# Attention layer on eight cores: bf16-split scores against fp32 row-strip scores, with masks copied in by ScalarE, VectorE block transposes, split feed-forward weights and an order per engine

## The chip, the cores and the metric

The kernel runs on the 8 cores of one Trainium2 chip. Each core takes 2 of the 16 batches and all the weights; the cores exchange nothing. The metric is the device time of the slowest core in microseconds (us). The engines of a core are TensorE (PE, matmuls; its weight loads are shown as PEld), VectorE (DVE), ScalarE (ACT), GpSimd (POOL) and SyncE (SP), which issues the loads and stores.

## What is computed

One decoder layer in fp32 with B = 16 batches, T = 112 target rows, S = 375 context rows, C = 256 columns and H = 16 heads of 16 columns:

```python
x = _layernorm(tgt, ln1_g, ln1_b)
q, k, v = (_heads(t) for t in jnp.split(x @ sa_wqkv, 3, axis=-1))
wei = jnp.einsum('bhtd,bhsd->bhts', q, k) * scale        # scale = C ** -0.5
wei = jnp.where(causal and not padded, wei, NEG_INF); wei = softmax(wei)
result = tgt + _merge(jnp.einsum('bhts,bhsd->bhtd', wei, v)) @ sa_wproj + sa_bproj
xq = _layernorm(result, ln2_g, ln2_b); xs = _layernorm(src, ln2_g, ln2_b)
k2, v2 = (_heads(t) for t in jnp.split(xs @ ed_wkv, 2, axis=-1)); q2 = _heads(xq @ ed_wq)
wei2 = softmax(jnp.einsum('bhtd,bhjd->bhtj', q2, k2) * scale)
result = result + _merge(jnp.einsum('bhtj,bhjd->bhtd', wei2, v2)) @ ed_wproj + ed_bproj
h = relu(_layernorm(tgt, ln3_g, ln3_b) @ ff_w1 + ff_b1)
result = result + (h @ ff_w2 + ff_b2)
```

## The kernel before

Each core works through four attention units: self-attention of its batches 0 and 1 (u = 0, 1), then cross-attention of the same (u = 2, 3). The feed-forward part reads the input alone and fills gaps. The program is one hand-written list, `program_steps()`, that every engine walks in the same order, each picking its own steps; engines meet by semaphores.

- **Start.** SP loads x, both contexts (`src1`, `src0`), then `vecs` (the gains and offsets of the norms), then weights. DVE takes row statistics (`stats1`, `stats_s`; L503, L507), POOL adds epsilon and takes the power (L401, L403), DVE normalises (L515). PE transposes (`xT`, L654); ACT scales into `xT1` (L448) and DVE into `xT3` (L568). `keep` steps are matmuls on ones.
- **Scores.** Queries and keys (`qk1`, `k2`, `q2`; L633) are split into three bf16 parts each: ACT copies (L454, L459), DVE subtracts (L577, L583), POOL for `k2` (L422). Six DMAs per tile (`slots`, L371 on SP and L412 on POOL) stack six products of parts along 96 partitions, in `q1st`, `k1st`, `q2st`, `k2st`. One bf16 matmul of 96 rows is then a head's score.
- **Softmax.** A first pass makes scores only for the row maximum (`max`: mask matmul L720, scores L724 or L726 into `mxb`, DVE's reduction L589 for four heads of 112 or L592 for one of 375). `maxT` transposes the maxima (L741), splits them in two bf16 rows and writes them by DMA as rows 96 and 97 of the query stack (L375, L416). A second pass (`score`: mask L758, L762 into `scb`) makes scores with the keys in the partitions and the maximum taken off; ACT takes the exponential (L479).
- **Weighting.** `pv` (L784) multiplies the probabilities by values with a column of ones, four heads in four column strips of `pvb`. ACT copies (`ot`, L486), PE transposes back (L791), DVE divides (L601, L606), PE transposes again (L796), ACT copies (L492), PE projects (`o3`, L803), DVE adds to `tb` (L620) or to `ostage` (L623), which SP stores (L379).
- **Feed-forward.** `ff1` gives eight tiles `hT` (ACT, L462), `ff2` four partial sums per batch that DVE adds to `tb` (L614). `wf1` and `wf2` are one load of 1 MB each.

What carries the stacked score is this pair of choices:

```python
K_PART = (0, 1, 2, 0, 1, 0)
Q_PART = (0, 0, 0, 1, 1, 2)
```

## Time and profile before

| | us |
|---|---|
| median of 3 runs | 126.93 (126.69 to 127.17) |
| span of the profiled execution, slowest core | 126.2 |
| spans of the 8 cores in it | 123.2 to 126.2 |
| busy in that span: PE, DVE, ACT, POOL | 92.6, 51.8, 42.0, 25.2 |
| chain that ended last: PE, DMA, issue | 49%, 29%, 6% |

The page gives the profiled execution by its span, from the first to the last instruction on its slowest core; what lies around the span is not in it. Busy is time in which an engine executes, whatever waits for it. The chain is followed back from the last instruction, at each step to what released it. The granted clock of PE is given in tenths of full speed (2.4 GHz); five is the lower level, 1.2 GHz. A PE busy time is modelled at the end of each matmul, and an fp32 matmul has two records.

### The profile page before, as it was taken

What the parts mean: (1) busy time and instruction counts of PE and PEld (TensorE: products, weight loads), DVE (VectorE), ACT (ScalarE), POOL (GpSimd) and SP (SyncE); (2) the same over time, 40 slices, a digit from 0 to 9 for tenths busy, and PEclk for the clock granted to TensorE, in tenths of its full rate; (3) what the DMA queues carried; (4) which work ended last, traced back from release to release, by engine and by line L of the source; (5) the groups of instructions that cost most, each with busy time, mean ns of one, the idle gap of its engine ahead of it and who ended that gap; (6) DMA issues with size and microseconds to landing.
All of it is one profiled execution on the core that took longest, in us unless ns stands there. A gap on an engine that the chain in (4) does not pass through costs nothing.

```text
span 126.2 us, 2470 instructions; the slowest of 8 cores (123.2 to 126.2 us)
## 1 busy us (share of the span) xinstructions
PE 92.6 (73%) x700; PEld 64.4 (51%) x700; DVE 51.8 (41%) x145; ACT 42.0 (33%) x103; POOL 25.2 (20%) x51
## 2 busy tenths in 40 slices
PE   4926039789019999997878079897089999999870
PEld 1314038465019776675564058664067666786550
DVE  5332272652003465325413045877035775240321
ACT  0000242653104148644623003421013165868310
POOL 3803030330000149207332005240001010100000
PEclk9995555899855599999999756999955999999999
DMA  2389951099997000000999700899700000030011
GB/s 61 91 178 232 344 219 47 14 157 128 127 243 293 6 4 1 6 0 3 153 121 124 82 0 0 146 144 117 72 0 1 5 0 1 8 84 5 0 36 39
DMA packets 7556, 10.39 MB, mean 82 GB/s; under 512 B 2634, under 2 KB 5880, under 8 KB 7288
## 3 DMA queue, kind: packets, MB, share of 16 engines
q1 hardware_dynamic: 6536, 8.71, 34.9%
q0 software_dynamic: 1008, 1.54, 9.1%
q8 instruction: 6, 0.10, 0.4%
q14 instruction: 6, 0.05, 0.2%
HBM read 5.55 MB, written 0.23 MB: 46 GB/s over the span
## 4 chain that ended last, share of the span: by engine, by line
PE 49%; DMA 29%; issue 6%; SPq 5%; DVE 5%; ACT 2%; POOL 1%; DVEq 0%; ACTq 0%; POOLq 0%
PE misc L633 19%; DMA q2st<-parts_stack_q 12%; DMA vecs<-by_dim 10%; PE scb L762 7%; PE pvb L784 7%; DMA q1st<-parts_stack_q 7%; PE mxb L726 5%; SPq L371 4%; PE misc L803 2%; PE mxb L720 2%; PE mxb L724 2%; PE scb L758 1%; SPq L367 1%; PE misc L678 1%; PE misc L791 1%
## 5 line engine op out<-in xcount | busy, mean ns | idle before, releaser
L592 DVE TENSOR_REDUCE negm<-mxb 112x1 f32<-112x375 f32 x32 | 16.5, 543 | 15.8 <-PE mxb L726 15.6
L479 ACT ACTIVATE prob<-scb 125x448 f32<-125x448 f32 (+1 forms) x32 | 16.7, 542 | 17.4 <-PE scb L762 16.8
L726 PE MATMUL mxb<-k2st,q2st 96*112 96x375 bf16 x32 | 11.4, 385 | 9.6 <-DMA q2st<-parts_stack_q 8.9
L726 PEld LDWEIGHTS mxb<-k2st,q2st 96*112 96x112 bf16 x32 | 4.8, 152 | 13.2 <-issue 12.5
L784 PE MATMUL pvb<-prob,v 125*17 125x112 f32 (+1 forms) x256 | 10.8, 263 | 0.2 <-issue 0.2
L633 PE MATMUL misc<-wf_sb,hT 128*112 128x256 f32 x32 | 10.3, 452 | 0.2 <-issue 0.2
L762 PE MATMUL scb<-q2st,k2st 98*125 98x112 bf16 x96 | 10.1, 236 | 0.0
L762 PEld LDWEIGHTS scb<-q2st,k2st 98*125 98x125 bf16 x96 | 8.7, 149 | 2.5 <-issue 2.0
L633 PE MATMUL misc<-xT,wqk_sb 128*128 128x224 f32 x16 | 6.0, 564 | 5.3 <-DVE xT L568 5.3
L633 PE MATMUL misc<-xT,wf_sb 128*128 128x224 f32 x32 | 7.9, 370 | 1.6 <-ACT aT L492 0.6
L589 DVE TENSOR_REDUCE negm<-mxb 112x4 f32<-112x448 f32 x8 | 4.9, 616 | 9.9 <-PE mxb L724 9.8
L633 PEld LDWEIGHTS misc<-xT,wqk_sb 128*128 128x128 f32 x16 | 4.8, 320 | 6.5 <-issue 6.2
L633 PE MATMUL misc<-wv_sb,xsT 128*125 128x256 f32 x24 | 7.9, 462 | 0.1
L720 PE MATMUL mxb<-identb,maskt 112*112 112x448 bf16 x8 | 3.8, 479 | 5.6 <-DMA q1st<-parts_stack_q 5.6
L633 PEld LDWEIGHTS misc<-wf_sb,hT 128*112 128x112 f32 x32 | 6.3, 209 | 1.7 <-issue 0.7
L633 PEld LDWEIGHTS misc<-xT,wf_sb 128*128 128x128 f32 x32 | 5.4, 189 | 3.3 <-issue 3.3
L468 ACT ACTIVATE v<-misc 125x256 f32<-125x256 f32 x6 | 2.3, 383 | 13.9 <-PE misc L633 12.3
L416 POOL DMA_DIRECT2D q2st<-mparts x4 | 2.1, 514 | 24.4 <-ACT mparts L471 24.4
L614 DVE TENSOR_TENSOR tb<-misc,tb 112x256 f32<-112x256 f32 x8 | 3.4, 425 | 7.9 <-PE misc L633 7.9
L784 PEld LDWEIGHTS pvb<-prob,v 125*17 125x17 f32 (+1 forms) x256 | 4.8, 96 | 3.0 <-issue 1.9
L448 ACT ACT_TABLE_LOAD x1 | 1.3, 1283 | 15.0 <-DMA vecs<-by_dim 15.0
L638 PE MATMUL mxb<-warm 128*128 128x512 bf16 x12 | 4.9, 590 | 1.9 <-DVE warm L519 1.9
(98 smaller groups left out, 151.0 us busy)
## 6 DMA issues: line engine op xcount, KB each, us to landing
wf_sb<-wf SPq DMA_DIRECT2D x2, 1024.0 KB, 11.5
k2st<-parts_stack_k SPq DMA_DIRECT2D x8, 188.0 KB, 8.5
k2st<-parts_stack_k POOLq DMA_DIRECT2D x4, 188.0 KB, 7.0
xs<-src SPq DMA_DIRECT2D x2, 375.0 KB
wqk_sb<-wqk SPq DMA_DIRECT2D x1, 512.0 KB, 10.3
wv_sb<-wv SPq DMA_DIRECT2D x2, 256.0 KB, 9.5
k1st<-parts_stack_k SPq DMA_DIRECT2D x4, 112.0 KB, 5.1
q1st<-parts_stack_q SPq DMA_DIRECT2D x4, 112.0 KB, 7.9
```

Source lines behind the costliest of these rows:

```text
L371: sp.dma_start(rows, part).then_inc(s_st[s], 16)
L479: A(prob[0:rows, n % PROB_SLOTS, :], scb[n % SCORE_BANKS][0:rows, 0:GH * T], ACT.Exp, scale=SCALE).then_inc(s_ex, 1)
L589: V.tensor_reduce(negm[:, u, i * GH:(i + 1) * GH], mx[0:T, 0:GH * T].rearrange("p (h s) -> p h s", h=GH), axis=AX_X, op=ALU.max, negate=Tr ...
L592: V.tensor_reduce(negm[:, u, i:i + 1], mx[0:T, 0:S], axis=AX_X, op=ALU.max, negate=True).then_inc(s_mx, 1)
L614: V.tensor_tensor(tb[:, b, :], bank[0:T, 0:C], tb[:, b, :], ALU.add).then_inc(s_read["dve"], 1)
L633: i = M(dst, lhs(k), rhs(k), start=(k == 0), stop=(k == n - 1))
L638: M(mxb[0][:, :], warm[:, 0:P], warm[:, :], start=True, stop=True)
L720: mm = M(mx[0:T, 0:GH * T].rearrange("p (h s) -> p h s", h=GH), maskt[:, u, :], identb[0:T, :].unsqueeze(1).broadcast_to([T, GH, T]), star ...
L724: mm = M(mx[0:T, j * T:(j + 1) * T], queries(u, rows, h), keys(u, rows, h), start=False, stop=(j == GH - 1))
L726: mm = M(mx[0:T, 0:S], queries(u, rows, first), keys(u, rows, first), start=True, stop=True)
L762: mm = M(sc[0:n, j * T:(j + 1) * T], keys(u, rows, h)[:, c * n:(c + 1) * n], queries(u, rows, h), start=(u >= BG), stop=(u >= BG or j == G ...
L784: mm = M(pvb[m][32 * j:32 * j + VW, g % KT * T:(g % KT + 1) * T], vals, prob[0:n, slot, j * T:(j + 1) * T], start=(c == 0), stop=(c == chu ...
```

## The change

The queries, keys and scores stay in fp32; parts, stacks and the DMAs that made them are gone.

- **Four-strip scores.** A tile of 128 columns (m = 0, 1) holds eight heads, so each strip of 32 partitions (j = 0 to 3) holds two. DVE multiplies the queries by `parity`, once with the odd heads zeroed and once with the even (`q1z`, `q2z`), so that a contraction over one strip's 32 rows gives one head. Each strip writes its own bank of a set of four PSUM banks, `xb`. That one set serves all score steps, called quads: `max1`, `sc1`, `max2`, `sc2`. It is freed in pairs of banks (`pair_free`). A quad of `max2` is four heads against 375 keys; a quad of `sc2` (three per batch, `REGIONS`) is 16 of the 48 pieces of head and context third.
- **Masks and maxima.** For self-attention ACT copies the mask into a pair of banks (`pre`: 112x2x448) and the matmuls add to it. The maxima go as two bf16 parts (`nm`) through PE into `nmT`, whose rows, two to a strip, a bf16 matmul with ones adds to the scores ahead of the products. No DMA is left in this path.
- **Pairs.** DVE's maxima and ACT's exponentials each read two banks at once.
- **Block transposes.** All 16 heads of a unit gather in one `pvb`. `att` turns it on DVE in blocks of 32x32, divides, and turns it back into `aT`; the rows of the projections are permuted on the host to suit.
- **Loads.** `wf1` and `wf2` in four transfers each; queries' and keys' weights apart; each context in one row of three context rows per partition, cut at 112 and 13 partitions; the padding mask as a column of `vecs`; `vecs` third. ACT executes one exponential of a single column at the start.
- **Order.** `program_steps()` gives five lists, one for each engine. Waits are put on the instruction that needs them and left out where an earlier wait covers them (`Arrivals`). Feed-forward sums gather in `fa` and join the residual on POOL (`fin`). Each batch's own norm of x goes by itself. `keep` is once 14 matmuls of 64 columns.

The diff, cut to its core:

```diff
-SLOTS = 6
-K_PART = (0, 1, 2, 0, 1, 0)
-Q_PART = (0, 0, 0, 1, 1, 2)
...
+QUADS = ("max1", "sc1", "max2", "sc2")
+REGIONS = (((0, 0), (0, 1)), ((0, 2), (1, 0)), ((1, 1), (1, 2)))
...
+    sp = [
+        ('load', 'x'), ('load', 'wq1'), ('load', 'vecs'), ('load', 'wf1_3'), ('load', 'wk1'), ('load', 'wv1'), ('load', 'src1'), ('load', 'wf1_2'),
...
+        xb = ps("xb", [P, JJ, 512])
...
-        mxb = [ps(f"mxb{i}", [P, 512]) for i in range(MAX_BANKS)]
-        scb = [ps(f"scb{i}", [P, 512]) for i in range(SCORE_BANKS)]
-        pvb = [ps(f"pvb{m}", [P, 512]) for m in range(KT)]
...
+        pvb = ps("pvb", [P, 512])
...
+        def pair_free(engine, i, s, jp):
+
+            prev = before_in(quads, s, 1)
+            if prev:
+                done = s_mx if prev[0] in ("max1", "max2") else s_ex
+                engine.held(i, done, upto(done, (prev, jp)))
...
+            for n in range(FF_PARTS):
+                f = slice(n * FT // FF_PARTS, (n + 1) * FT // FF_PARTS)
+                c = slice(f.start * P, f.stop * P)
+                loads[f"wf1_{n}"] = (wf1_sb[:, :, c], wf1[:, :, c])
+                loads[f"wf2_{n}"] = (wf2_sb[:, f, :], wf2[:, f, :])
...
+                if kind == "load" and s[1] in ("src0", "src1"):
+
+                    b = int(s[1][-1])
+                    rows = src[b:b + 1, :, :].rearrange("a (s c) n -> s (a c) n", c=3)
+                    nc.sync.dma_start(xs[b][0:T, :, :], rows[0:T]).then_inc(s_load[s[1]], 16)
+                    nc.sync.dma_start(xs[b][T:SC, :, :], rows[T:SC]).then_inc(s_load[s[1]], 16)
...
-                elif kind in ("stack_q1", "stack_k1", "stack_q2", "stack_k2"):
-                    sp.wait_ge(*parts_made(s))
-                    for rows, part in slots(s, False):
-                        sp.dma_start(rows, part).then_inc(s_st[s], 16)
-                elif kind == "maxT":
-
-                    sp.wait_ge(s_read["dve"], upto(s_read["dve"], s))
-                    sp.dma_start(max_row(s, 1), mparts[s[1]][s[2]][:, 1, :]).then_inc(s_mrow2[s], 16)
+                    nc.sync.dma_start(dst, source).then_inc(s_load[s[1]], 16)
...
+            act.wait_ge(s_warm, 1)
+            A(first[:, :], warm[:, 0:1], ACT.Exp).then_inc(s_first, 1)
...
+                elif kind == "pre":
+                    of, b, jp = s[1:]
...
+                    source = (maskq if of == "max1" else maskt)[:, b, :].unsqueeze(1).unsqueeze(1).broadcast_to([T, 2, MP, T])
+                    i = A(xb[0:T, 2 * jp:2 * jp + 2, 0:MP * T].rearrange("p j (h s) -> p j h s", h=MP), source, ACT.Copy)
+                    pair_free(act, i, (of, b), jp)
+                    i.then_inc(s_pre, 1)
...
+                elif kind in ("sc1", "sc2"):
...
+                        i = A(prob[0:n, slot_of(s, jp), :, :], xb[0:n, 2 * jp:2 * jp + 2, 0:MP * T], ACT.Exp, scale=SCALE)
+                        act.held(i, s_xf, upto(s_xf, (s, jp))).then_inc(s_ex, 1)
...
+                elif kind == "max2":
+                    b, m, par = s[1:]
+                    for jp in range(2):
+                        i = V.tensor_reduce(negm[:, BG + b, m * PR + par, 2 * jp:2 * jp + 2], xb[0:T, 2 * jp:2 * jp + 2, 0:S],
+                                            axis=AX_X, op=ALU.max, negate=True)
+                        dve.held(i, s_xf, upto(s_xf, (s, jp))).then_inc(s_mx, 1)
...
+                elif kind == "att":
+
+                    u = s[1]
+                    dve.held(V.transpose(ot[:, :, :].rearrange("p x i -> p (x i)"), pvb[:, :]), s_pv, upto(s_pv, pe_od.last("pv", u))).then_inc(s_ot, 1)
+                    dve.held(V.reciprocal(rden[:, :], ot[:, :, HD]), s_ot, upto(s_ot, s)).then_inc(s_rd, 1)
+                    for m in range(KT):
+                        regions = slice(m * PR * JJ, (m + 1) * PR * JJ)
+                        i = V.tensor_tensor(att[:, m, :, :, :].rearrange("p q j d -> p j q d"), ot[:, regions, 0:HD].rearrange("p (j q) d -> p j q d", j=2),
+                                            rden[:, regions].rearrange("p (j q) -> p j q", j=2).unsqueeze(3).broadcast_to([P, 2, JJ, HD]), ALU.mult)
+                        dve.held(i, s_rd, upto(s_rd, s)).then_inc(s_dv, 1)
+                    prev = before_in(dve_od.of("att"), s, 1)
+                    if prev:
+                        dve.wait_ge(s_full, upto(s_full, ("o3", prev[1])))
+                    for m in range(KT):
+                        i = V.transpose(aT[:, m, :], att[:, m, :, :, :].rearrange("p q j d -> p (q j d)"))
+                        dve.held(i, s_dv, upto(s_dv, (s, m)))
+                    i.then_inc(s_at, 1)
...
+                            for par in range(PR):
+                                at = (m * PR + par) * T
+                                last = m == KT - 1 and par == PR - 1
+                                for j in range(JJ):
+                                    rows = slice(32 * j, 32 * (j + 1))
+                                    i = M(xb[0:T, j, at:at + T], q1z[rows, m, par, cols], k1t[rows, m, cols], start=False, stop=last,
+                                          skip_group_check=True)
+                                    pe.held(i, s_pre, upto(s_pre, ("pre", kind, b, j // 2)))
+                                    if last and j % 2 == 1:
+                                        i.then_inc(s_xf, 1)
...
+                elif kind == "max2":
+                    b, m, par = s[1:]
+                    pe.wait_ge(s_read["dve"], upto(s_read["dve"], ("q2", b)))
+                    pe.wait_ge(s_read["act"], upto(s_read["act"], ("k2", b, m)))
+                    for j in range(JJ):
+                        rows = slice(32 * j, 32 * (j + 1))
+                        i = M(xb[0:T, j, 0:S], q2z[b][rows, m, par, :], k2t[b][rows, m, :], start=True, stop=True)
+                        pair_free(pe, i, s, j // 2)
+                        if j % 2 == 1:
+                            i.then_inc(s_xf, 1)
+                elif kind == "sc2":
+                    b, q = s[1:]
+                    u = BG + b
+                    (m0, c0), (m1, c1) = REGIONS[q]
+                    pe.wait_ge(s_read["act"], upto(s_read["act"], max((("nm", u, m) for m in (m0, m1)), key=act_od.at.get)))
+                    for j in range(JJ):
+                        rows = slice(32 * j, 32 * j + 2)
+                        if m0 == m1:
+                            shift = nmT[rows, u, m0 * PR:(m0 + 1) * PR, :].unsqueeze(1).broadcast_to([2, 2, PR, T])
+                            i = M(xb[0:SC, j, 0:MP * T].rearrange("p (c r t) -> p c r t", c=2, r=PR), onesb[rows, 0:SC], shift, start=True, stop=False)
+                        else:
+                            i = M(xb[0:SC, j, 0:MP * T].rearrange("p (h t) -> p h t", h=MP), onesb[rows, 0:SC], nmT[rows, u, :, :], start=True, stop=False)
+                        pair_free(pe, i, s, j // 2)
+                    for r, (m, c) in enumerate(REGIONS[q]):
+                        for j in range(JJ):
+                            rows = slice(32 * j, 32 * (j + 1))
+                            i = M(xb[0:SC, j, r * PR * T:(r + 1) * PR * T], k2t[b][rows, m, c * SC:(c + 1) * SC],
+                                  q2z[b][rows, m, :, :].rearrange("p r t -> p (r t)"), start=False, stop=(r == 1))
+                            if r == 1 and j % 2 == 1:
+                                i.then_inc(s_xf, 1)
...
```

**SP's row at the start.** Names are target tile and source; before:

```order
L367 DMA tb<-x 112x2x256
L367 DMA xs1<-src 125x3x256
L367 DMA xs0<-src 125x3x256
L367 DMA vecs<-by_dim 128x20
L367 DMA wps_sb<-wps 128x512
L367 DMA wqk_sb<-wqk 128x1024
L367 DMA wv1_sb<-wv1 128x512
L367 DMA wk2_sb<-wk2 128x512
```

now:

```order
L328 DMA tb<-x 112x2x256
L328 DMA wq1_sb<-wq1 128x512
L328 DMA vecs<-vm 128x21
L328 DMA wf1_sb<-wf1 128x2x256
L328 DMA wk1_sb<-wk1 128x512
L328 DMA wv1_sb<-wv1 128x512
L324 DMA xs1<-src 112x768
L325 DMA xs1<-src 13x768
```

The norms' vectors moved ahead of both contexts, and the queries' weights alone stand between x and them; the first quarter of `wf1` and the keys' weights follow.

**PE's row around the first maxima.** Before, the scores of four heads follow the mask matmul, in banks `mxb0` and `mxb1` in turn, with context work between:

```order
L633 MATMUL misc1<-xT3,wf1_sb 128x224 x2
L633 MATMUL misc0<-xsT0,wk2_sb 128x375 x2
L633 MATMUL misc1<-xsT0,wk2_sb 128x375 x2
L633 MATMUL misc0<-xT3,wf1_sb 128x224 x2
L720 MATMUL mxb0<-identb,maskt 112x448
L724 MATMUL mxb0<-k1st,q1st 112x112 x4
L678 MATMUL misc1<-ident,xs1 128x125 x3
L720 MATMUL mxb1<-identb,maskt 112x448
```

now, one quad of `max1` is 16 matmuls into `xb`:

```order
L589 MATMUL misc1<-xT1,wk1_sb 128x224 x2
L589 MATMUL misc2<-xT1,wq1_sb 128x224 x2
L589 MATMUL misc0<-xT1,wk1_sb 128x224 x2
L589 MATMUL misc1<-xT3,wf1_sb 128x224 x2
L680 MATMUL xb<-k1t,q1z 112x112 x16
L589 MATMUL misc2<-xT3,wf1_sb 128x224 x2
L589 MATMUL misc0<-xT3,wf1_sb 128x224 x2
L589 MATMUL misc1<-wv1_sb,xT1 112x256 x2
L589 MATMUL misc2<-xT3,wf1_sb 128x224 x2
L680 MATMUL xb<-k1t,q1z 112x112 x16
L758 MATMUL misc0<-identb,nmx 128x112 x4
```

The context work in between (`sT`, `k2`) moved behind both maxima; hidden tiles of the feed-forward (`xT3`, `wf1`) stand in its place.

**PE's row near the end.** Before, second scores (`scb`) alternate with weighting (`pvb`), a unit's third of four heads at a time:

```order
L784 MATMUL pvb0<-prob,v21 17x112 x4
L762 MATMUL scb1<-q2st1,k2st1 125x112 x4
L784 MATMUL pvb0<-prob,v21 17x112 x4
L784 MATMUL pvb1<-prob,v21 17x112 x4
L762 MATMUL scb0<-q2st1,k2st1 125x112 x4
L784 MATMUL pvb1<-prob,v21 17x112 x4
L762 MATMUL scb1<-q2st1,k2st1 125x112 x4
L784 MATMUL pvb1<-prob,v21 17x112 x4
L796 MATMUL misc0<-ident,att1 128x112
```

now, each quad of `sc2` is four matmuls of the maxima's shift and eight of the products:

```order
L589 MATMUL misc1<-wf2_sb,hT 112x256 x2
L713 MATMUL xb<-nmT,onesb 125x448 x4
L720 MATMUL xb<-q2z1,k2t1 125x224 x8
L589 MATMUL misc2<-wv2_sb,xsT1 125x256 x2
L589 MATMUL misc0<-wf2_sb,hT 112x256 x2
L715 MATMUL xb<-nmT,onesb 125x448 x4
L720 MATMUL xb<-q2z1,k2t1 125x224 x8
L589 MATMUL misc1<-wf2_sb,hT 112x256 x2
L745 MATMUL pvb<-prob,v20 17x112 x16
L713 MATMUL xb<-nmT,onesb 125x448 x4
L720 MATMUL xb<-q2z1,k2t1 125x224 x8
L745 MATMUL pvb<-prob,v21 17x112 x48
```

The weighting of the last batch moved behind the last quad, and value projections and hidden sums stand between the quads.

## Rows read from the trace of the kernel before

**Rows 1.** The page: busy sum, granted clock in 40 slices, chain by engine.
```profile
PE 92.6 (73%) x700; PEld 64.4 (51%) x700; DVE 51.8 (41%) x145; ACT 42.0 (33%) x103; POOL 25.2 (20%) x51
...
PEclk9995555899855599999999756999955999999999
...
PE 49%; DMA 29%; issue 6%; SPq 5%; DVE 5%; ACT 2%; POOL 1%; DVEq 0%; ACTq 0%; POOLq 0%
```

**Rows 2.** Chain of waits in time: start us, length us, what.
```profile
2.63 12.30 DMA vecs<-by_dim
...
17.81 6.00 PE misc L633 x16
...
28.28 8.48 DMA q1st<-parts_stack_q
...
65.03 7.91 DMA q2st<-parts_stack_q
```

**Rows 3.** Timeline of the start: start us, busy us, engine, line, operation.
```profile
4.25 0.75 DVE L503 BATCH_NORM_STATS2 stats<-tb 112x6 f32<-112x256 f32 x2 [0.88 <-DMA tb<-x]
...
9.70 0.70 DVE L515 TENSOR_SCALAR xn<-tb,mv,rstd 112x256 f32<-112x256 f32 x2
...
16.94 0.94 DVE L568 TENSOR_SCALAR xT<-misc,vecs 128x224 f32<-128x224 f32 x2 [0.60 <-ACT xT L448]
```

**Rows 4.** Stretches: busy of PE, PEld, DVE, ACT, POOL; granted clock; DMA share; GB/s.
```profile
5.00:6.00 1.00, 1.00 (x4) 0.29 (x2) 0.25 (x3) 0.00 (x0) 0.54 (x3) 1.00 0.35 88
14.00:16.00 2.00, 0.00 (x0) 0.00 (x0) 1.08 (x3) 1.00 (x1) 0.00 (x0) 0.50 1.07 416
```

**Rows 5.** Chain of waits in time: scores and weighting.
```profile
49.13 0.19 PE scb L758
...
103.74 0.32 PE pvb L784 x8
...
107.80 0.51 PE pvb L784 x16
```

**Rows 6.** Stretches of 0.05 us, records of L784 on PE alone.
```profile
113.40:113.45 0.05, 0.04 (x4) 1.00 0.00 0
...
113.50:113.55 0.05, 0.05 (x8) 1.00 0.00 0
```

**Rows 7.** By line and shape, weight loads: line, engine, tiles, shapes, count, busy, mean.
```profile
L784 PEld LDWEIGHTS pvb<-prob,v 125*17 125x17 f32 x192 | 3.6, 96 | 1.9 <-issue 1.3
...
L803 PEld LDWEIGHTS misc<-wps_sb,aT 128*112 128x112 f32 x8 | 1.4, 177 | 0.2
```

**Rows 8.** By line and shape, DVE and ACT: mean ns is the second number.
```profile
L592 DVE TENSOR_REDUCE negm<-mxb 112x1 f32<-112x375 f32 x32 | 16.5, 543 | 15.8 <-PE mxb L726 15.6
...
L479 ACT ACTIVATE prob<-scb 112x448 f32<-112x448 f32 x8 | 4.1, 539 | 2.2 <-PE scb L762 2.1
...
L589 DVE TENSOR_REDUCE negm<-mxb 112x4 f32<-112x448 f32 x8 | 4.9, 616 | 9.9 <-PE mxb L724 9.8
...
L486 ACT ACTIVATE ot<-pvb 128x224 f32<-128x224 f32 x8 | 2.8, 353 | 1.3 <-PE pvb L784 1.3
...
L451 ACT ACTIVATE xsT<-misc,vecs 128x375 f32<-128x375 f32 x4 | 2.7, 663 | 7.7 <-PE misc L678 7.7
...
L606 DVE TENSOR_TENSOR att<-misc,rden 112x128 f32<-112x128 f32 x8 | 2.3, 292 | 1.2 <-DVE rden L601 1.0
...
L572 DVE TENSOR_SCALAR xqT<-misc,vecs 128x112 f32<-128x112 f32 x4 | 1.4, 387 | 0.6 <-PE misc L696 0.6
```

**Rows 9.** Chain of waits in time: residual to next transposes, and the end.
```profile
55.68 0.44 DVE tb L620
...
59.14 0.38 PE misc L696 x2
...
122.23 0.88 PE misc L803 x4
...
123.62 0.42 DVE ostage L623
```

More of the change, by code:

```diff
@@ L120, in last, with __init__, due, wait_ge @@
         return next(s for s in reversed(self.steps) if s[:len(start)] == start)
-def layer_kernel(nc, x, src, pad_mask, wqk, wv1, wk2, wv2, wq2, wps, wpe, wf1, wf2, by_dim, row_bias, out):
+class Arrivals:
+    def __init__(self, engine):
+        self.engine = engine
+        self.seen = {}
+    def due(self, s, n):
+        new = n > self.seen.get(id(s), 0)
+        if new:
+            self.seen[id(s)] = n
+        return new
+    def wait_ge(self, s, n):
+        if self.due(s, n):
+            self.engine.wait_ge(s, n)
+    def held(self, instruction, s, n):
+        if self.due(s, n):
+            instruction._wait_ge(s, n)
+        return instruction
+def layer_kernel(nc, x, src, vm, wq1, wk1, wv1, wk2, wv2, wq2, wps, wpe, wf1, wf2, row_bias, out):
     B, T, C = x.shape
@@ L297, in misc_bank @@
             return misc[miscs.index(step) % MISC_BANKS]
-        def place_of(split):
-            kind, m = split[0], split[-1]
-            if kind == "qk1":
-                return (("stack_q1",), ("stack_k1",))[m // KT], m % KT, NT
-            return ("stack_" + kind, split[1]), m, {"q2": T, "k2": S}[kind]
-        def split_parts(split):
-            stack, m, n = place_of(split)
-            return [parts[stack][:, part, m, 0:n] for part in range(3)]
-        def queries(u, rows, h):
-            m, hh = divmod(h, HH)
-            b = u % BG
-            return q1st[rows, hh, m, b * T:(b + 1) * T] if u < BG else q2st[b][rows, hh, m, :]
@@ L341, in parts_made, with of_score, halves_of, slot_of @@
[L341 to L345 removed]
+        def of_score(u, q):
+            return ("sc1", u) if u < BG else ("sc2", u - BG, q)
+        def halves_of(pv):
+            return (0, 1) if pv[1] < BG else sorted({m for m, _ in REGIONS[pv[2]]})
+        def slot_of(score, jp):
+            return (2 * scores.index(score) + jp) % PROB_SLOTS
```

704 lines of the change are left out of this document (311 added, 393 removed), and 38 rows, old and new, of tables (MISC_READER, act, dve, pe).

## The prediction

> **What bounds the kernel now.** I read first the page's slices and its chain of waits [rows 1]: TensorE (PE) is busy for 73% of the span, yet the chain puts 29% on transfers, and the granted clock stands at half speed in four groups of slices, each behind a wait. The chain in order of time shows what those waits are [rows 2]: 12.30 us for `vecs`, then 6.00 us of self-attention projections at half clock, then 8.48 us in which the split queries and keys are stacked by DMA, then 7.91 us for the cross-attention stack of batch 0; one more like the last, of 7.72 us, follows at 83.83. So four transfers of about 36 us hold the end, and the slow clock behind them comes on top. The program is one long dependent chain per batch; PE's busy sum is not its bound.
>
> **Durations.** Off TensorE, I price by shape [rows 8]. A VectorE (DVE) maximum takes 0.543 us for 375 columns and 0.616 for 448: 1.0 ns a column, so 0.92 for a pair of 375 and 1.06 for a pair of 448. ScalarE (ACT) takes 0.353 for 224 columns and 0.539 for 448: 0.83 ns a column, so 0.91 for the new pairs of 448 (the exponential and the mask copy alike). Between an instruction and its reader on another engine I put 0.1, behind PE 0.2.
>
> On TensorE, a weighting group of four fp32 matmuls (8 records, 112 columns, four column strips) is worth 0.32 us alone and 0.51 for two [rows 5]: 0.19 for one more group, 0.13 to come in from another shape. Four records start within 0.05 us and four more within the next 0.1 [rows 6], so column strips run side by side. That makes 1.7 ns a column of fp32 for four strips together; a bf16 matmul of 448 columns takes 0.19 [rows 5].
>
> **The unknown: row strips.** No row shows four matmuls that contract over 32 rows each, side by side. Lower end: they overlap as the column strips do. A first maximum then fills in 0.9 (4 x 0.19 + 0.13), a score in 1.1 (shift 0.19, 2 x 0.38, 0.13 and a little), a second maximum in 0.76 (375 x 1.7 ns + 0.13). Upper end of what I think possible: the streams overlap, but weights come in one after the other. A weight record takes 0.177 for 112 columns and 0.096 for 17 [rows 7], or 0.85 ns a column: 0.095 for each record of these. The first maximum has 32 such records (3.0 us), a score 16 and its shift (1.8), the second maximum 8 (0.76). I take the lower end, since the weighting groups are the nearest row, and keep the upper one for the range. The Trainium skill, "TensorE: Matmul & The Clock Gate", section "Part 3: Packing small matmuls", measures 3.07 times for four such row strips, not 4; by that my fills of 16.7 us in all would be about 21.8, an estimate of 5 us more, at most 4 of them in the open. No run here shows it yet.
>
> **The sum, stage by stage.** Order rows say what follows what; times are from the rows above.
>
> A, to 9.0 us. The statistics of x start at 4.25 and take 0.75 for two sets; normalising came only at 9.70, behind the context's statistics on DVE, and the scaled transposes at 16.94, behind `vecs` [rows 3]. Now each batch goes by itself. From a batch's statistics to its transposes the later norm takes 3.46 less the add of 0.44 [rows 9], so 3.0; with the second batch interleaved (0.38 more for its statistics, under the first one's power on POOL) normalised rows stand at 7.0 to 7.3. Mask tiles (0.9) lie beside the first transposes; scaled transposes end near 9.0, against 17.8 before. `vecs` is third now: 0.50 MB have to land, which at 88 GB/s, the slow early rate, takes 5.7 us, at 416 GB/s 1.2 [rows 4]: in time by either. `wk1`, with 1.03 MB up to it, is due at 9.5: on time from 140 GB/s on, up to 4 us late below.
>
> B, 4.0. Four projections and one hidden tile, 448 columns each: 5 x 0.76. No split, no stack: the 8.48 us go whole.
>
> C, 11.8. One set of four PSUM banks, `xb`, serves everything, so from here the path runs fill, read, fill. Fill 0.9; two maxima 2.2; high and low part of the maximum 0.65 (two instructions of 16 columns, each under the 0.292 that 128 columns take [rows 8], and a hand-over); the context's normalising 1.2, which stands in DVE's row; maxima of batch 1 2.2; then ACT has to copy the mask in again before the scores: 1.0 for the second pair; fill and hand-over 1.3; exponentials 1.84; weighting 0.5. The first batch's mask copies hide beside projections. The copies replace sixteen bf16 mask matmuls of 0.19 each; eight copies of 0.91 on ACT are 7.3 us, of which this stage has one on the path and the next two.
>
> D, 12.5. Behind the first exponentials ACT has 5.3: shifts 0.54, mask copies 2 x 0.91, three context transposes of 0.663 [rows 8], two hidden tiles 0.9. Then fill 1.3, exponentials 1.84, weighting 0.5, and the turn of batch 1: block transposes, reciprocal and two products. No row shows a block transpose. By the slope of 1.0 ns its 512 columns are 0.68; the 128-column product is 0.292 [rows 8]. Lower bound: as a product of 128 columns, 0.3; upper: four passes, 2.2. I take 0.68: 0.68, a reciprocal of 0.2 by the same slope, 2 x 0.29 for the products, 2 x 0.29 to turn back, 0.35 of hand-overs: 2.4. Cross queries 0.8 and two adds 0.85 stand behind it on DVE. Batch 0's residual, statistics and normalising, 3.46 us from 55.68 to 59.14 before [rows 9], run meanwhile.
>
> E, 12.7. Four second maxima of batch 0, two pairs each at 0.92 plus hand-over: 4 x 2.0. Between them on DVE: batch 1's residual and statistics 2.5 (3.46 without POOL's part), shift parts 0.65, `xq` 2 x 0.387 [rows 8], queries 0.8. Fills lie under DVE.
>
> F, 28.2. Four maxima of batch 1 (8.0), shift parts 0.65 and 0.65 of open fill; six score quads, each fill 1.1, hand-over 0.2 and two exponentials 1.84: 3.14, 18.9 together. In them the next fill can't hide, since the shift of all four strips comes ahead of the products in PE's row, and the third strip's waits for the second pair's exponential. The value projections, hidden sums and weighting lie inside ACT's 1.84.
>
> G, 6.8. Weighting 0.5, turn 2.4, projection 0.88 and 0.4 [rows 9], add 0.42, and from that add's end to the span's end 2.15 as before.
>
> Sum: 9.0 + 4.0 + 11.8 + 12.5 + 12.7 + 28.2 + 6.8 = 85.0 of span. The profiled execution's span is 126.2, 0.7 below the runs' median of 126.93; so 85.7 us. The feed-forward weights' split costs six more issues on SP's queue, where nothing waits behind them but other loads, and lets the first hidden tile start on a quarter; I cost it at nothing, and rival 2 is its price if the loads come late.
>
> **Rivals.** (1) Weight loads of the strips in turn: the path's first maxima pay 2.1 each, the scores 0.7 eight times: 8.6 with what overlaps, less a little, 94. For it: a weight record of 112 columns (0.177) is nearly as long as the stream of 224 (0.38 for both halves, 0.19 each). Against it: in [rows 6] four records start within 0.05 us, and each had weights of its own, of 17 columns though. A part of it, streams of four in 1.3 times the time of one, gives 90 and shares this rival's chance. (2) Loads stay at the early 88 GB/s until past `wk1`, and the context comes late too: 4 us, 90. For it: the row of 88 GB/s stands where the context was loaded. Against: the context comes after five other loads now, and in two pieces of 112 and 13 partitions. (3) The clock falls to half in F, where PE waits for each exponential: six fills double, 6.6, 92. The fives in [rows 1] stand only behind long idle times, and F has none. (4) The change does not do what it says: strips run in turn, weights hidden. Four times the streams, 57, and 2 for coming in make 59 instead of 16.7 us of fills; DVE covers some 9: 119. (5) Slower than before: neither strips nor weights overlap, so that each of 256 fp32 records takes its own 0.177 and its stream (0.095 for 112 columns, 0.19 for 224, 0.32 for 375): 17.4 + 11.7 + 31.8 + 35.2 = 96 us, of which 71 more than charged lie on the path: 157. It decides from the point where the fills cost 58 us in all, 3.4 times what I charge. Against it stand [rows 6].
>
> **How the numbers follow.** My forecast, 78 to 92, has 0.62: its lower end takes off the context's normalising in C (1.2), the hand-overs of F (2) and late starts in A, D and G (4); its upper end adds waits of one engine's fixed row on another's, some 6 us. Rival 1 has 0.13, 2 0.08, 3 0.06, 4 0.04, 5 0.03; 0.04 is left for below 78. The range 78 to 97 takes in the forecast and rivals 1 to 3. About 0.5% is what a measurement of this kernel can tell from no change. All but rival 5 are faster by far more: faster 0.96, same 0.01, slower 0.03.
>
> **What would show it.** A: scaled transposes near 9, `vecs` landed by 8. Strips: records of one score starting four at a time, a score fill of about 1.1. C to F: `xb` never free for long, DVE's maxima of 0.92 and 1.06, ACT's pairs of 0.91. F: 3.1 us from one score quad's exponentials to the next. G: block transposes near 0.7. Wrong would make it: row strips in a staircase, half clock in F, or PE waiting on weights from HBM past 10 us.

## The result and the profile after

The changed kernel takes **86.28 us** (median of 5 runs, 84.89 to 87.04) against 126.69 us before (5 runs): 40 us less. The ratio is 0.672, 95% interval 0.667 to 0.676. Ratios, here and in the table below, compare runs in the fast state alone (84.89 and 85.51 us here), and a dash stands where a kernel had only one. The forecast was 85.7 us, range 78 to 97. The total came out, but not its parts: one stage was 4.7 us longer than forecast, and three others together about as much shorter.

The page of the profiled execution (span 84.7 us on core 1), answering to [rows 1]: busy times, the granted clock and the loads' rate in 40 slices of 2.12 us, and the chain of waits by engine and by line.

```profile
PE 77.0 (91%) x767; PEld 52.1 (62%) x767; DVE 50.2 (59%) x127; ACT 35.9 (42%) x61; POOL 10.4 (12%) x23
...
PEclk9999955589999999999999999999999999999999
...
GB/s 0 232 67 202 272 184 239 210 310 270 118 260 226 40 0 8 0 0 0 0 8 0 0 0 0 4 0 0 0 8 0 0 0 8 0 0 8 0 21 88
...
PE 70%; DVE 11%; DMA 9%; SPq 2%; issue 1%; POOL 1%; POOLq 1%; DVEq 0%
```

PE is busy for 91% of the span, not 73, and the chain runs on it for 70%. The stacks are gone, and the only half clock left on this core is that of slices 5 to 7. The chain in order of time shows what stands there (start and length in us):

```profile
3.15 7.91 DMA wk_sb<-wk
...
11.19 6.31 PE misc L589 x16
17.50 0.98 PE xb L680 x32
18.49 3.33 PE misc L589 x16
...
51.92 0.34 PE xb L713 x4
52.26 0.76 PE xb L720 x16
...
76.35 2.47 PE pvb L745 x96
```

PE waits for `wk1` (issued at 3.15, landed at 11.06), and four steps of one projection or hidden tile each then take 6.31 us instead of 4 x 0.76, at the 1.2 GHz level of the clock. From 17.5 on the chain stays on fills and PE steps but for three stretches: 22.8 to 29.9 us (VectorE's second pair of maxima, then the statistics, rstd and normalising of a context), 1.0 us of a maximum at 62.5, and the end from 78.8. The cores differ in this, which matters, since the time is that of the slowest of eight (span and mean granted clock of each):

```profile
core 0: 83.5 us, clock 0.980
core 1: 84.7 us, clock 0.960
...
core 3: 81.8 us, clock 1.000
core 4: 80.2 us, clock 1.000
```

Cores that wait for `wk1` equally long (1.83 us on core 1, 1.93 on core 3) fare differently: core 1 falls to half clock and loses some 3 us, core 3 does not. What they differ in lies in the first half alone: from the start of the second set's exponentials (31.75 us on core 3, 34.72 on core 1) to the end of VectorE's last instruction it is 47.8 us on all eight cores. On core 3 another load stands in the chain instead, that of the row biases: nearly 12 us from issue to landing, then POOL's sum of them, and only then VectorE's first hidden sum, for which it had waited 1.42 us with PE behind it.

```profile
13.99 11.82 DMA rowb<-row_bias
...
25.95 0.73 POOL rowb L360
...
26.78 0.44 DVE fa L566
```

The durations that the sum was made of, on core 1, by shape (line, engine, operation, tile; count; busy us, mean ns; idle before):

```profile
L533 DVE TENSOR_REDUCE negm<-xb 112x2 f32<-112x750 f32 x16 | 14.3, 934 | 7.0 <-PE xb L700 6.8
L432 ACT ACTIVATE prob<-xb 125x896 f32<-125x896 f32 x12 | 10.4, 915 | 13.6 <-PE xb L720 13.6
...
L526 DVE TENSOR_REDUCE negm<-xb 112x8 f32<-112x896 f32 x4 | 4.2, 1087 | 2.6 <-PE xb L680 2.6
L396 ACT ACTIVATE xb<-maskt 112x896 f32<-112x896 bf16 x4 | 3.6, 922 | 0.0
...
L548 DVE STREAM_TRANSPOSE ot<-pvb 128x512 f32<-128x512 f32 x4 | 2.9, 713 | 2.3 <-PE pvb L745 2.3
```

Forecast were 0.92, 0.91, 1.06, 0.91 and 0.68 us. The stages, in us, by the forecast's own bounds (its stage ends with the last scaled transpose, the first maximum's fill starting, the first weighting, the first second maximum being read, the last one of batch 0, the last exponential, the span's end):

| stage | forecast | core 1 | core 3 |
|---|---|---|---|
| A | 9.0 | 8.8 | 8.6 |
| B | 4.0 | **8.7** | **5.7** |
| C | 11.8 | 11.9 | 11.9 |
| D | 12.5 | 11.6 | 11.7 |
| E | 12.7 | 10.6 | 10.6 |
| F | 28.2 | 26.6 | 26.5 |
| G | 6.8 | 6.6 | 6.7 |
| sum (before rounding) | 85.0 | 84.7 | 81.8 |

### The profile page after: what moved, and what is told of

It reads as the page before. It is cut to its first block, busy times and chain, and to the rows that moved or that the text cites. A ratio compares the mean times of both kernels' runs of the same rounds, so it can differ in the third digit from the quotient of the medians.

```text
span 84.7 us, 1922 instructions; the slowest of 8 cores (80.2 to 84.7 us)
## 1 busy us (share of the span) xinstructions
PE 77.0 (91%) x767; PEld 52.1 (62%) x767; DVE 50.2 (59%) x127; ACT 35.9 (42%) x61; POOL 10.4 (12%) x23
## 3 DMA queue, kind: packets, MB, share of 16 engines
q1 hardware_dynamic: 3892, 5.78, 26.6%
## 4 chain that ended last, share of the span: by engine, by line
PE 70%; DVE 11%; DMA 9%; SPq 2%; issue 1%; POOL 1%; POOLq 1%; DVEq 0%
PE misc L589 36%; PE xb L700 11%; DMA wk_sb<-wk 9%; PE pvb L745 7%; PE xb L720 5%; DVE xs L458 3%; DVE negm L526 2%; PE xb L680 2%; PE misc L766 2%; SPq L328 2%; PE xb L713 2%; PE misc L634 1%; DVE stats L444 1%; DVE negm L533 1%; POOL rstd L355 1%
## 5 line engine op out<-in xcount | busy, mean ns | idle before, releaser
L432 ACT ACTIVATE prob<-xb 125x896 f32<-125x896 f32 (+1 forms) x16 | 13.8, 915 | 13.9 <-PE xb L720 13.6
L533 DVE TENSOR_REDUCE negm<-xb 112x2 f32<-112x750 f32 x16 | 14.3, 934 | 7.0 <-PE xb L700 6.8
L700 PE MATMUL xb<-k2t,q2z 32*112 32x375 f32 x64 | 9.9, 518 | 0.2
L355 POOL TENSOR_TENSOR rstd<-veps,mhalf 112x1 f32<-112x1 f32 (+1 forms) x6 | 4.0, 675 | 34.5 <-DVE veps L451 34.5
L595 PE MATMUL xb<-warm 128*128 128x512 bf16 x11 | 4.9, 627 | 1.9 <-DVE warm L462 1.9
L700 PEld LDWEIGHTS xb<-k2t,q2z 32*112 32x112 f32 x64 | 3.5, 169 | 4.3 <-ACT prob L432 1.6
L589 PE MATMUL misc<-xsT,wk_sb 128*128 128x375 f32 x16 | 6.0, 495 | 0.0
L720 PE MATMUL xb<-q2z,k2t 32*125 32x224 f32 x96 | 5.9, 349 | 0.0
L526 DVE TENSOR_REDUCE negm<-xb 112x8 f32<-112x896 f32 x4 | 4.2, 1087 | 2.6 <-PE xb L680 2.6
L589 PEld LDWEIGHTS misc<-wv_sb,xsT 128*125 128x125 f32 x24 | 4.1, 187 | 2.2 <-issue 1.6
```

The lines of the kernel that those rows point to most:

```text
L355: i = G.tensor_tensor(rstd[0:rows, w, b, 0:n], veps[0:rows, w, b, 0:n], mhalf[0:rows, 0:n], ALU.pow)
L432: i = A(prob[0:n, slot_of(s, jp), :, :], xb[0:n, 2 * jp:2 * jp + 2, 0:MP * T], ACT.Exp, scale=SCALE)
L526: i = V.tensor_reduce(negm[:, b, :, 2 * jp:2 * jp + 2].rearrange("p h j -> p j h"), xb[0:T, 2 * jp:2 * jp + 2, 0:MP * T].rearrange("p j (h ...
L533: i = V.tensor_reduce(negm[:, BG + b, m * PR + par, 2 * jp:2 * jp + 2], xb[0:T, 2 * jp:2 * jp + 2, 0:S], axis=AX_X, op=ALU.max, negate=True)
L589: i = M(dst, lhs(k), rhs(k), start=(k == 0), stop=(k == n - 1))
L595: i = M(xb[:, n % JJ, :], warm[:, 0:P], warm[:, :], start=True, stop=True)
```

## The experiments

Each run changes the changed kernel. Beside the time stand two figures that keep the clock apart: the median span of those cores, over all runs, whose mean granted clock was at least 0.99, and how many core spans were below that.

| run | us, median (range, runs) | ratio to before | span at full clock | below |
|---|---|---|---|---|
| changed kernel | 86.28 (84.89 to 87.04, 5) | 0.672 [0.667, 0.676] | 81.45 | 12 of 40 |
| `wk1` first | 85.72 (83.01 to 93.31, 5) | - | 80.95 | 10 of 40 |
| row biases early | 84.56 (83.78 to 92.71, 5) | 0.665 [0.661, 0.669] | 81.40 | 9 of 40 |
| both | 84.97 (84.78 to 85.13, 4) | 0.671 [0.668, 0.673] | 80.75 | 6 of 32 |
| more keep-alive | 86.23 (85.54 to 86.90, 4) | 0.679 [0.673, 0.684] | 81.80 | 4 of 32 |
| one load per ff weight | 87.34 (85.84 to 87.90, 4) | - | 81.70 | 25 of 32 |
| dense quarters | 83.27 (82.94 to 84.78, 4) | 0.655 [0.650, 0.660] | 81.00 | 3 of 32 |
| full-row products | 100.39 (99.51, 101.27) | - | 95.20 | 6 of 16 |
| turns done twice | 87.36 (86.26, 88.46) | - | 83.90 | 6 of 16 |
| dense, biases early | 84.01 (83.12 to 84.70, 4) | 0.664 [0.656, 0.671] | 80.80 | 3 of 32 |
| masks by PE | 87.27 (85.36 to 87.76, 5) | - | 83.40 | 10 of 40 |
| dense, biases early, POOL moved | 83.49 (83.13 to 83.97, 4) | 0.659 [0.654, 0.663] | 80.00 | 3 of 32 |
| the same, loads by need | **82.50** (81.62 to 84.39, 6) | **0.644** [0.640, 0.648] | 79.50 | 1 of 48 |

How far two such figures may differ by themselves is seen in `k1 1`, the projection that waits for `wk1`: with the loads ahead of it unchanged it started, as a mean of eight cores, at 10.8 us in the changed kernel, 9.8 in the run with row biases early, and 10.4 to 10.5 in those with full-row products, turns done twice and masks by PE. A difference of half a microsecond in the span column is therefore a hint, not a proof. The 47.8 us from the second set's exponentials on stand on every core of every profiled run but two (full-row products and turns done twice), so all other edits act on what lies ahead.

Theory: the loss of stage B is a load that comes late, with the clock behind it. Rival: another load or step takes its place, and the first half then takes as long without that wait.

**`wk1` first.**

```diff
-('load', 'wf1_3'), ('load', 'wk1'),
+('load', 'wk1'), ('load', 'wf1_3'),
```

> One entry of SP's order moves: the load of `wk1` stands ahead of the first quarter of the feed-forward weights. In the changed kernel that quarter landed 7.4 us after its issue, about 1.1 us ahead of `wk1`. Theory (the late `wk1` is what stage B lost): `k1 1` starts near 10.1 instead of 11.2, PE's wait for `wk1` falls from 1.8 to about 0.7 us, the clock of the slowest core does not fall to half behind it, and the time falls by 1 us (wait alone) to 4 us (wait and clock), to 82 to 85 us. Rival (what stands next takes the gain): on the cores that kept full clock the row-bias load lands at 25.9 us, and the first hidden sum's reader on VectorE waits for it with PE behind; then those cores keep their 81.4 to 81.8 us of span, and only cores that had lost clock gain.

On all eight cores of the profiled run `k1 1` started at 8.8 to 9.3 us without a wait for `wk1`, and the first maximum's fill near 12.3, earlier than forecast. Yet spans at full clock fell by 0.5 us only. On five of the eight cores VectorE now waited for the row biases (1.1 to 2.7 us), and the first hidden sum's add started there at 25.3 to 26.5, where the changed kernel's full-clock cores had it. On five cores (two of them the same) PE waited 1.2 to 2.5 us for the second quarter of `wf1`. Both theories hold in part: the wait was where B lost, and the next two loads took most of it back. The theory's time, 82 to 85 us, was missed (85.72), and 10 of 40 core spans still lost clock.

**Row biases early.**

```diff
-('load', 'wf2_2'), ('load', 'rowb'), ('load', 'wv2'),
+('load', 'wf2_2'), ('load', 'wv2'),
-('load', 'wf1_1'), ('o3', 0), ('load', 'src0'),
+('load', 'wf1_1'), ('load', 'rowb'), ('o3', 0), ('load', 'src0'),
```

> One entry of SP's order moves: the row biases are loaded ahead of the second context, not after `wf2_2`. On core 3, which kept full clock, VectorE waits 1.42 us (up to 26.78) ahead of the first hidden sum, with the row-bias addition of POOL behind the landing at 25.9. Theory (on undisturbed cores this load, not `wk1`, is the wait that the first half ends on): those cores lose up to 1.3 us of span, to about 80.2; on the slowest core of the earlier profile, which was 3 us later for its clock, nothing changes. Time 84 to 86. Rival (the POOL additions only move to where they slow VectorE's normalising or maxima, 2.41 us for three where 1.06 stood): no gain, 81.5 of span on full-clock cores.

VectorE waits for the row biases on no core, but the span at full clock is unchanged (81.40). PE waits for `wk1` again on five cores (0.6 to 2.1 us) and for the second quarter of `wf1` on seven (0.4 to 1.6), and POOL's two adds now fall on VectorE's normalising on all eight cores (2.4 us for three instructions, against 1.06 on core 3 of the changed kernel). The rival was right on the span. The interval of its time overlaps that of the changed kernel.

**Both.** 

> Both moves together. If each of the two waits stands alone on the path, the gains add: full-clock cores fall by 1.1 (`wk1`) plus up to 1.3 (row biases), to a span near 79, the time to 81 to 83. If the row biases bound what the first move could give, this run gains about 1 us or more over the first and the first gains little. If neither is on the path, it stays at 85 to 86.

Spans fell by 0.7, not 2.4. On seven of the eight cores PE waits for the second quarter of `wf1` (0.2 to 2.2 us), and POOL's adds fall on the normalising on all eight (2.41 us). PE's row on core 1:

```profile
12.75 1.05 PE L680 MATMUL xb<-k1t,q1z 32*112 32x112 f32 x32
16.04 1.75 PE L589 MATMUL misc<-xT,wf_sb 128*128 128x224 f32 x8 [2.23 <-DMA wf_sb<-wf]
```

So it is not one late load. PE's fixed row runs along the stream of loads, and whichever load stands too far back in it is the next wait.

**More keep-alive.**

```diff
-('q1', 0), ('mT',), ('k1', 1),
+('q1', 0), ('mT',), ('keep', 1, 28), ('k1', 1),
```

The step also waits until its bank has been read.

> 28 more keep-alive matmuls of 64 columns (about 0.06 us each, 1.7 in all) stand between the mask transpose and `k1 1`, in the time in which PE waited for `wk1`; nothing else moves. Theory (the half clock came from that wait): no core shows a granted clock below 1.0 in 10 to 17 us, the spans of all cores close up to 81 to 82, and the time falls by about 2 to 3 us to 83 to 84, with no change on the cores that had full clock. Rival (the clock falls for some other cause): some cores still show half clock and 3 us more, and the time stays at 85 to 87.

Fewer cores lost clock (4 of 32 instead of 12 of 40), but one did in each of the four runs, and one is enough for the slowest of eight. PE still waited up to 2.1 us behind these matmuls. The time did not move. Long waits and half clock go together in the counts: 25 of 32 core spans with waits of 1.8 to 3.7 us for `wk1` (next run), 12 of 40 with 0.6 to 2.4 in the changed kernel, 1 of 48 with none (last run). That the wait alone brings the fall is not shown, nor that keep-alive work of this size prevents it.

**One load for each feed-forward weight.**

```diff
-('load', 'wf1_3'), ... ('load', 'wf1_0'), ('load', 'wf2_0'), ... ('load', 'wf2_3'),
+('load', 'wf1'), ('load', 'wf2'),
-                    pe.wait_ge(s_load[f"wf1_{s[1] * FF_PARTS // FT}"], 16)
+                    pe.wait_ge(s_load["wf1"], 16)
```

> The split of the feed-forward weights is undone: `wf1` and `wf2` come as one transfer of 1 MB each, in the places of their first quarters. The prediction costed the split at nothing. Theory (PE's fixed row runs along the stream of loads, at about 0.25 MB a us over all loads): 0.75 MB more ahead of `wk1` puts its landing 3 us back, to about 14, and PE's wait from 1.8 to about 4.8; the time rises by 3 us, or more where the clock falls behind the longer wait, to 88 to 91 us. Rival (larger pieces move faster: 4 KB rows in place of 1 KB, up to the 0.416 MB a us that the kernel before showed late in its loads): `wk1` lands within 1 us of 11 and what comes behind it earlier; the time stays at 85 to 86 or falls.

PE waited 1.8 to 3.7 us for `wk1` (0.6 to 2.4 before), 25 of 32 core spans lost clock, and the median rose by about 1 us, with ranges that overlap (85.84 to 87.90 against 84.89 to 87.04). `k1 1` started only 1.3 us later on average (12.1 against 10.8), not 3 us. The larger pieces do move faster, as the rival has it (270 GB/s a core from 2 to 20 us, as a mean of eight cores, against 232 in the changed kernel and 235 in the two runs on the same chip with the old quarters, full-row products and turns done twice), but not enough.

**Dense quarters.**

```diff
-        wf1_sb = sb("wf1_sb", [P, KT, FT * P])
+        wf1_sb = sb("wf1_sb", [P, FF_PARTS, KT, FT * P // FF_PARTS])
-                loads[f"wf1_{n}"] = (wf1_sb[:, :, c], wf1[:, :, c])
+                loads[f"wf1_{n}"] = (wf1_sb[:, n, :, :], wf1[:, n, :, :])
```

> The quarters of `wf1` keep their places in SP's order, but are laid out quarter by quarter in memory and on the chip, so that each partition's part of a quarter is one run of 2 KB, not two of 1 KB: 512 pieces fewer in all. Theory (bytes set the rate of the load stream): no change, 85 to 86 us, `wk1` at about 11 and the row biases at about 26 on full-clock cores. Rival (the count of pieces sets it, some 93 ns of one of the 16 engines each): 512 x 0.093 / 16 = 3 us less up to the row biases, of which up to the 1.4 us that VectorE waited for them leave the span: 83.5 to 84.5 us.

The time fell to 83.27, its interval clear of that of the changed kernel. `k1 1` started at 9.6 us on average, against 10.4 to 10.5 in those two runs with the old quarters, and 29 of 32 spans stayed at full clock. On the six cores that waited for the row biases they landed at 24.6 to 25.5 us, so the rival's 3 us off the whole stream are not seen. That the quarter ahead of `wk1` passes faster would explain the gain; it is not shown, since the run with row biases early had 9.8 with the old layout, on another chip. The size of the gain is uncertain too: the run with dense quarters and early row biases, below, has less.

**Full-row products.**

```diff
-k2t[b][rows, m, c * SC:(c + 1) * SC], q2z[b][rows, m, :, :]
+k2t[b][:, m, c * SC:(c + 1) * SC], q2z[b][:, m, :, :]
```

> In the six score fills of the cross attention each product contracts over all 128 rows instead of its strip of 32, so four strips can no longer run side by side; each score then sums four heads' products, which this run accepts. A full-row product of 224 columns took 0.38 us in the projections. Theory (the strips overlap fully, the predicted lower end): the 8 products of a fill go from 0.76 to 8 x 0.37 = 3.0 us, 2.2 more for each of six fills that lie on the path, 13.4 us in all, so about 99 to 100 us; the ratio of the two fills is then near 4. Rival (the Trainium skill, "TensorE: Matmul & The Clock Gate", section "Part 3: Packing small matmuls", measured 3.07 times): the fill with strips would already be 0.98 of 3.0 us. Other rival (the fills are hidden behind ScalarE's exponentials): less than 5 us.

13.75 us more at full clock (95.20 against 81.45), 13.4 expected. One fill, in the chain of that kernel's core 2:

```profile
47.64 0.34 PE xb L713 x4
47.98 3.22 PE xb L720 x16
```

3.22 us against 0.76 with strips: 4.2 times for the eight products. So the strips overlap fully, the predicted lower end; the 3.07 times of the Trainium skill, "TensorE: Matmul & The Clock Gate", section "Part 3: Packing small matmuls", is not what this shape shows. The six fills lie almost wholly on the path: of the 6 x 2.46 = 14.8 us that they grew by, 13.8 are in the time from the second set's exponentials to VectorE's last instruction (61.6 instead of 47.8 us on every core).

**Turns done twice.**

```diff
+ V.transpose(ot2[:, :, :]..., pvb[:, :])   # held on the weighting, nobody reads ot2
  V.transpose(ot[:, :, :]..., pvb[:, :])
```

> VectorE's block transpose of the weighted values (128 partitions, 512 columns, out of PSUM) is done twice in each of the four sets, the first time into a tile that nobody reads. Theory: each more costs 0.71 us; the last set's stands on the path with certainty and the second one's (stage D) probably, the third's is hidden behind ScalarE: 1.4 to 2.1 us more, 87 to 88 us. Rival (VectorE has slack wherever it turns, and waits for PE anyway): 0.7, the last set alone.

2.45 us more at full clock, above both. From the start of the second set's exponentials to the end it is 51.6 us instead of 50.1; from the first hidden sum's add to those exponentials 5.5 instead of 5.0. So about 1.5 us of the three later turns (of 2.1) and 0.5 of the first (of 0.7) lie on the path, 2.1 in all, the theory's upper end. The other 0.4 lies ahead of that add, where the loads scatter the cores anyway. VectorE has little slack where it turns, not even in the first set, which the forecast took as hidden.

**Dense quarters and early row biases.** 

> Two edits that each gained by themselves: the quarters of `wf1` laid out densely, and the row biases loaded ahead of the second context. In the run with dense quarters alone VectorE still waited 1.1 to 2.4 us on six of eight cores for the row biases (landing near 25.3), in the run with early row biases no core did. Theory (after `wk1` the row biases are the next load that the fixed row meets, and behind them nothing of the loads is late): the first hidden sum's add starts near 25.0 instead of 25.6 to 26.5, the spans fall from 81.1 to about 80.0, the time from 83.3 to about 82.2. Rival (the load stream as a whole is the limit, so what is moved back, the second context or the value weights, now comes late): the spans stay at 81.

No core waited for the row biases, and spans fell only from 81.0 to 80.8: the rival's number, but not its cause. No value weights are waited for, and the context on two cores for 0.2 and 0.4 us. POOL's adds fall beside VectorE's normalising on all eight cores (2.41 us; with dense quarters alone on two), and PE waits for `wk1` on five (0.2 to 2.2 us). The ratio overlaps that of the changed kernel, so this second run with dense quarters does not repeat the first one's clear gain.

**Masks by PE.**

```diff
+for j in range(JJ):
+    M(xb[0:T, j, 0:MP * T]..., identb[0:T, 0:T], mask, start=True, stop=False)
-i = A(xb[0:T, 2 * jp:2 * jp + 2, 0:MP * T]..., source, ACT.Copy)
```

> The part of the change that lets ScalarE copy the masks in is undone: four bf16 products of 448 columns with the identity (0.19 each) open each of the four self-attention sets on PE, and ScalarE's eight copies of 0.91 us go. The prediction had one copy on the path in stage C and two in D. Theory: 0.9 less in C and up to 1.8 less in D, against 0.76 of PE at most twice: 0.5 to 1.5 us faster, 84 to 85.5, and less where loads are waited for. Rival (PE is what the chain runs on, 70 of 100 parts of it, and the copies lie in ScalarE's slack): 4 x 0.76 of PE more, up to 1.5 us slower.

2 us slower at full clock (83.40 against 81.45): the rival, and a little more. One group of that kernel's chain on core 4, where it stands four times:

```profile
12.29 0.76 PE xb L671 x4
```

Four products are 0.76 us, 0.19 each as in [rows 5], and all four groups lie on the chain: 3.0 us, of which, by the difference of the two, the copies that went give back about 1. The copies are a gain because the chain runs on PE here, which the prediction did not count.

**POOL moved.** The two row-bias sums go ahead of the second context's rstd, the residual's add behind VectorE's normalising.

```diff
-('stats_s', 0), ('resid',),
+('bias',), ('stats_s', 0), ('resid',),
+                    pool.wait_ge(s_norm, upto(s_norm, ("norm_s", 0)))
```

> The run with dense quarters and early row biases, and two POOL steps moved: the sum of the row biases stands ahead of the second context's rstd, the residual's add waits until VectorE has normalised the second context. Theory (POOL's adds slow VectorE down: three normalising instructions took 2.41 us beside them and 1.06 without): the normalising takes 1.06 again, the context's transposes start up to 1.2 us sooner, and the time falls by 0.5 to 1.2 us against the run before it. Rival (VectorE's normalising is covered by the exponentials and the weighting on PE): PE's wait there was 0.54, so at most 0.5, or nothing.

In the changed kernel, core 1, VectorE normalises beside POOL's adds:

```profile
27.36 0.73 POOL L360 TENSOR_TENSOR rowb<-rowb 112x256 f32<-112x256 f32 x1
27.43 2.41 DVE L458 TENSOR_SCALAR xs<-xs,mv,rstd 125x256 f32<-125x256 f32 x3 [0.60 <-POOL rstd L355]
28.04 1.33 POOL L362 TENSOR_TENSOR tb<-tb,rowb 112x512 f32<-112x512 f32 x1
```

And with POOL moved, core 0:

```profile
23.05 1.05 DVE L458 TENSOR_SCALAR xs<-xs,mv,rstd 125x256 f32<-125x256 f32 x3 [0.61 <-POOL rstd L355]
24.24 1.27 POOL L362 TENSOR_TENSOR tb<-tb,rowb 112x512 f32<-112x512 f32 x1 [1.24 <-DVE xs L458]
```

1.05 instead of 2.41 us on all eight cores, and in the changed kernel itself 1.06 on the four cores whose adds came later. The exponentials of the second set follow those of the first after 7.0 instead of 7.7 us, and spans fall by 0.8, within the theory's 0.5 to 1.2; the times (83.49 against 84.01) overlap. The Trainium skill, "SBUF — State Buffer", section "Who interferes with whom", says that VectorE and GpSimd share a pair of ports, for which a VectorE instruction in a two-port mode contends (it lists `tensor_scalar` among those that can), and that whoever issues first holds the pair for its whole instruction while the other is blocked. The rows agree as to the loss (1.36 us); the runs show neither the mode nor the port.

**Loads by need.**

```diff
-('load', 'wf1_3'), ('load', 'wk1'), ('load', 'wv1'), ('load', 'src1'), ('load', 'wf1_2'), ('load', 'wf1_1'),
+('load', 'wk1'), ('load', 'wf1_3'), ('load', 'wf1_1'), ('load', 'src1'), ('load', 'wv1'), ('load', 'wf1_2'), ('load', 'rowb'),
```

> The run with dense quarters, early row biases and the moved POOL steps, and the first loads in the order in which PE's row meets them: `wk1`, the fourth and the second quarter of `wf1`, the second batch's context, `wv1`, the third quarter. With `wk1` moved ahead alone the wait went on to the second quarter (2.2 us on the cores of that run), which now stands third. Theory (the first half is PE's fixed row against the stream of loads, and only a stream in the row's own order lets the gain through): `k1 1` starts near 9 us without a wait on every core, none falls to half clock, full-clock spans go from 80.0 to about 79.2, the time to 81.5 to 82.5. Rival (the stream's bytes, about 5.5 MB by 26 us at 223 GB/s, are the limit in any order): the wait turns up again at a later load (the context, the value weights), spans stay at 80 and the time at 83.5.

This version beats both kernels: 82.50 us, its interval clear of all others. `k1 1` starts at 8.6 to 9.3 us without a wait on every core, of 48 spans one lost clock, and the span at full clock is 79.5: near the theory's 79.2. The slowest core's clock and its chain, by engine and by line:

```profile
PEclk9999999999999999999999999999999999999999
...
PE 66%; DMA 13%; SPq 9%; DVE 4%; issue 2%; POOLq 1%; DVEq 0%
PE misc L589 30%; DMA wf_sb<-wf 13%; PE xb L701 11%; PE pvb L746 8%; SPq L328 7%; PE xb L721 6%; PE misc L767 2%; PE xb L714 2%; PE xb L691 2%; SPq L325 2%; PE misc L635 1%; SPq L324 1%; DVE negm L533 1%; PE misc L759 1%; PE xb L716 1%
```

The rival is not gone, its place has moved to where it costs less: on two of the eight cores PE waits 0.6 and 1.3 us for a later quarter of `wf1` near 20 us, and on seven VectorE waits 0.6 to 1.7 us for the context, longest on the slowest.

## Why the prediction was right in the sum and wrong in a stage

- **A** came as worked out: scaled transposes at 8.8 for 9.0, `vecs` in time.
- **B is the step that failed**: "`wk1`, with 1.03 MB up to it, is due at 9.5: on time from 140 GB/s on, up to 4 us late below." By the rates of slices 1 to 4, (232 + 67 + 202 + 272) GB/s x 2.12 us, 1.64 MB had landed by 10.6 us, and `wk1` had not. The rate was enough; that the loads land in the order of their issue was the error. What is issued later takes its share. The wait itself cost 1.8 us on the slowest core, the half clock behind it about 3, and the prediction had put that fall only behind the waits of before. Its rival 2 had the place and nearly the price (4 us) at a chance of 0.08, but by another cause, a stream that stays at 88 GB/s. One of the prediction's own signs of being wrong came: PE waited on weights past 10 us on six of the eight cores.
- **C** was right in its sum (11.9). Behind it, on four of the six cores of full clock, a load (the row biases) holds the next step by 0.8 to 1.5 us, which the prediction did not look at. The mask copies on ScalarE were counted as a cost; the runs show 2 us of gain against PE.
- **D** 0.9 too long: the turn took 1.95 (0.72, 0.25, 0.49, 0.50 in a row), not 2.4, and POOL's adds gave back part of it in VectorE's normalising, unforeseen.
- **E** 2.1 too long: between the four maxima VectorE had 2.7 us of work, not 4.7, since rstd passed while VectorE read the second maximum and batch 1's queries came behind the fourth maximum; two maxima took 1.78, not 2.0.
- **F** 1.6 too long: four maxima by 0.2 each, six quads 3.0 instead of 3.14 (two overlapping exponentials take 1.73, not 1.84). Fill and strips were as put: 0.34 + 0.76 for a fill. No half clock came in F, so rival 3 fell. Rivals 1, 4 and 5 fell with the fill of 0.76 and the run on full rows.
- **G** as forecast. POOL's last add is awaited for 0.64 us, but the projection beside it ends less than 0.1 us before that add.
- **The split at nothing** was wrong: undone, `k1 1` started 1.3 us later and more cores lost clock (25 of 32 against 12 of 40), about 1 us in the median. Laid out densely, it gave a ratio of 0.655 instead of 0.672 (2.1 us), and of 0.664 (1.0 us) with the row biases moved as well; spans at full clock fell by 0.45 and 0.65 us, and 3 of 32 core spans lost clock in each.
- **Around the span** the prediction added 0.7, the difference of the profiled span, 126.2, and the runs' median, 126.93. In each of the five runs the time exceeds that run's longest span by 1.5 to 1.7 us: this term was 0.9 too small.

So +4.7 in B and +0.1 in C stand against -0.2, -0.9, -2.1, -1.6 and -0.2 elsewhere. The span came out 0.3 below the sum and the time, 86.28, 0.6 above the forecast. That the parts cancel so closely is luck: nothing in the working ties the late load to the overestimates of D, E and F.

## What to carry to other kernels

When a long wait was taken out of the front of this kernel, the stream of loads became its bound. So list for each early load what else is in flight until the engine's row reaches it, and give the stream that row's order, with row biases and other small late-looking tensors in it. The time of eight cores is that of the one that waited longest and lost its clock, so a wait may cost more than its length: here 1.8 us of waiting was followed by some 3 us of half clock. Look where POOL works on SBUF beside a VectorE step on the path.

## What the runs showed of the hardware

- Loads issued one behind the other on one queue do not land so: `wk1` landed 7.91 us after its issue, when 1.64 MB had passed and 1.03 MB were up to it.
- Eight fp32 products on four strips of 32 rows, with weights of 125 columns each, ran 4.2 times as fast as the same eight on full rows (0.76 against 3.22 us).
- VectorE's block transpose of 128 x 512 fp32 out of PSUM took 0.71 us, 1.4 ns a column.
- Three normalising instructions of VectorE took 2.41 us beside POOL's adds, 1.05 without them.
- The two feed-forward weights in one load of 1 MB each, not in four of 256 KB, went with a rate of 270 GB/s a core instead of 232 to 235 (mean of eight cores, 2 to 20 us), yet the load behind the first of them, `wk1`, was used 1.3 us later.
- Of two cores with the same wait of 1.8 to 1.9 us one kept 2.4 GHz and one fell to 1.2; what decides between them stays open.
